# A softmax-attention and local-attention stack on one core: another order of the work within a layer's turn

### What is the reference?

```python
x = x + attn_a(layernorm(x), ...)      # causal, 16 heads of 8, three sets of weights
x = x + ffn(layernorm(x), ...)         # the stack below
x = x + attn_b(layernorm(x), ...)      # causal, with ALiBi
x = x + ffn(layernorm(x), ...)         # the stack again

# ffn: DEPTH = 6 layers, 16 heads of 64, window 32, DIM 128, hidden 341
for i in range(DEPTH):
    x = attn_layer(shift_tokens(x), Wqkv[i], q_scale[i], k_scale[i], Wo[i]) + x
    x = ffn_layer(shift_tokens(x), ln_g[i], ln_b[i], W1[i], b1[i], W2[i], b2[i]) + x

def attn_layer(x, Wqkv, qs, ksc, Wo):
    q, k, v = split(x @ Wqkv, 3)              # 3 * 1024 columns
    q = l2norm(q) * qs;  k = l2norm(k) * ksc  # norm over the 64 of a head
    q = rotary(q);  k = rotary(k)
    # a window of 32 queries sees its own and the previous 32 keys
    attn = softmax(where(mask, -max, q @ k.T * 8.0))
    return (attn @ v) @ Wo

def ffn_layer(x, g, bln, W1, b1, W2, b2):
    a, gate = split(layernorm(x, g, bln) @ W1 + b1, 2)
    return a * gelu(gate) @ W2 + b2
```

### Which lines change?

The load of the output weights waits one turn longer, and the load of the q weights moves into the turn of the k weights. TensorE's turn begins with the scores, and the value products of a tile come in the turn after. The value projection stands behind the key transposes, and the probability transposes end the turn. The waits for the scores' and the value products' inputs sit inside the last transpose of the group ahead of them. ScalarE, GpSimd and VectorE get new orders as well. No instruction is added or taken out.

```diff
--- before.py
+++ after.py
@@ -1095,16 +1095,15 @@
                                 if i == 8:
                                     sp.wait_ge(*done("tables_done", 6))
                                     load_scales(sp, L + 1)
-                                elif i == 11:
+                                elif i == 12:
                                     sp.wait_ge(*done("q_ready", TILES))
                                     load_wq(sp, L + 1)
-                                elif i == 12:
                                     sp.wait_ge(*done("k_ready", TILES))
                                     load_wk(sp, L + 1)
                                 elif i == 13:
                                     sp.wait_ge(*done("v_ready", TILES))
                                     load_wv(sp, L + 1)
-                                elif i == 17:
+                                elif i == 18:
                                     sp.wait_ge(*done("g_ready", 8))
                                     load_wo(sp, L + 1)
                                 elif i == 22:
@@ -1144,8 +1143,6 @@
                                     pe.wait_ge(*done("k_read", t))
                                 u, o = t % TILES // QT, WIN + t % QT * P
                                 for x in range(2):
-                                    if x == 1 and a == 0:
-                                        weigh_may_start(t - 4)
                                     last = nc.tensor.matmul(ps[:, x, :], xa[:, u, o:o + P],
                                                             wqk[:, a * INNER + x * CH:a * INNER + (x + 1) * CH], start=True, stop=True)
                                 last.then_inc(N["qk"[a] + "_ready"], 1)
@@ -1188,6 +1185,8 @@
                                     pe.wait_ge(*done("k_placed", t))
                                 pe.wait_ge(*done("q_unit", t + 1))
                                 for x in range(8):
+                                    if x == 7:
+                                        weigh_may_start(t - 3)
                                     last = nc.tensor.transpose(ps[:, 2 + x // 4, (x % 4) * P:(x % 4 + 1) * P],
                                                                qkn[:, 0, x * P:(x + 1) * P], ident[:])
                                 last.then_inc(N["q_turned"], 1)
@@ -1197,7 +1196,7 @@
                                     return
                                 pe.wait_ge(*done("q_placed", t + 1))
                                 pe.wait_ge(*done("k_unit", t + 1))
-                                turn_over("k", qkn[:, 1, :], (scores_may_start, t - 1))
+                                turn_over("k", qkn[:, 1, :], ())
 
                             def transpose_p(t):
                                 if not 0 <= t < tiles:
@@ -1207,13 +1206,13 @@
                                 else:
                                     pe.wait_ge(*done("p_placed", t))
                                 pe.wait_ge(*done("p_done", t + 1))
-                                turn_over("p", pn[:, :, :].rearrange("p h j -> p (h j)"), ())
+                                turn_over("p", pn[:, :, :].rearrange("p h j -> p (h j)"), (scores_may_start, t + 1))
 
                             def score(t):
 
                                 if not 0 <= t < tiles:
                                     return
-                                if not 0 <= t + 1 < tiles:
+                                if not 0 <= t - 1 < tiles:
                                     scores_may_start(t)
                                 for h in range(LH):
                                     e = 64 * (h % 2)
@@ -1240,7 +1239,7 @@
 
                                 if not 0 <= t < tiles:
                                     return
-                                if not 0 <= t + 4 < tiles:
+                                if not 0 <= t + 3 < tiles:
                                     weigh_may_start(t)
                                 for k in range(4):
                                     for w in range(4):
@@ -1333,21 +1332,21 @@
                                 last.then_inc(N["w2_ready"], 1)
 
                             for i in turns:
+                                score(i)
+                                project_qk(i + 3, 0)
+                                ln_mean(i - 1)
+                                gate(i - 1)
+                                transpose_q(i + 2)
+                                weigh(i - 1)
+                                output(i - 1)
                                 project_qk(i + 3, 1)
+                                project(i - 1)
                                 ln_variance(i - 1)
-                                project(i - 1)
                                 other(i - 1)
                                 transpose_k(i + 2)
-                                score(i + 1)
                                 project_v(i + 2)
+                                ln_spread(i)
                                 transpose_p(i)
-                                ln_mean(i)
-                                ln_spread(i)
-                                project_qk(i + 4, 0)
-                                weigh(i)
-                                gate(i)
-                                output(i)
-                                transpose_q(i + 3)
 
                         for x in range(2):
                             last = nc.tensor.matmul(ps[:, 4 + x, :], identb[:], lmask[:, 0, :].unsqueeze(1).to_broadcast([P, 8, 2 * WIN]), start=True, stop=True)
@@ -1470,19 +1469,19 @@
                                     nc.scalar.activation(gl[0:w, g, :], ps[0:w, 7, :], ACT.Gelu, bias=b1[0:w, 1, g:g + 1]).then_inc(N["gelu_done"], 1)
 
                             for i in turns:
-                                place_mask(i + 1)
-                                place_k(i + 2)
                                 deviations(i + 3)
                                 place_v(i + 2)
                                 place_p(i)
                                 square_qk(i + 4, 0)
+                                gelu(i)
                                 exponentials(i + 1)
+                                ln_square(i)
+                                square_qk(i + 4, 1)
                                 take_weighed(i)
-                                ln_square(i)
-                                gelu(i)
-                                square_qk(i + 4, 1)
                                 place_q(i + 3)
                                 ln_deviation(i)
+                                place_mask(i + 2)
+                                place_k(i + 3)
 
                         program(0, BEFORE, False)
                         with act.Fori(0, DEPTH - 1) as L:
@@ -1529,13 +1528,13 @@
                                 table(pool, a)
 
                             for i in turns:
-                                add_rotated(i + 4, 0)
-                                next_table(i + 4, 0)
+                                add_rotated(i + 3, 0)
+                                next_table(i + 3, 0)
+                                add_rotated(i + 3, 1)
+                                next_table(i + 3, 1)
+                                scale_to_unit(i + 3, 0)
+                                scale_to_unit(i + 3, 1)
                                 normalise(i + 1)
-                                add_rotated(i + 4, 1)
-                                next_table(i + 4, 1)
-                                scale_to_unit(i + 4, 0)
-                                scale_to_unit(i + 4, 1)
 
                         program(0, BEFORE, False)
                         with pool.Fori(0, DEPTH - 1) as L:
@@ -1674,20 +1673,20 @@
                                                                xb[64:P, u, o + 1:o + 1 + CH], ALU.add, ALU.add).then_inc(N["out_done"], 1)
 
                             for i in turns:
+                                sum_qk(i + 3, 1)
+                                ln_scale(i)
+                                product(i - 1)
+                                reciprocal_norms(i + 3)
+                                take_projected(i - 1)
                                 subtract_maxima(i + 1)
-                                reciprocal_norms(i + 3)
-                                ln_scale(i)
                                 ln_centre(i)
                                 rotate_qk(i + 4, 0)
-                                stream(i)
-                                sums(i + 1)
                                 sum_qk(i + 4, 0)
                                 take_weighed(i)
+                                sums(i + 1)
+                                stream(i)
                                 rotate_qk(i + 4, 1)
-                                sum_qk(i + 4, 1)
-                                product(i)
                                 ln_factors(i)
-                                take_projected(i)
 
                         program(0, BEFORE, False)
```

### What does the profiler show before the change?

The page is one execution under the profiler, slowest core; times in us unless marked ns, Lnnn a source line. Parts: engine busy times, 40 slices in busy tenths (PEclk is TensorE's granted clock), DMA queues, the critical chain, the costliest instruction groups (busy, mean ns, idle before and its releaser), DMA issues. The chain is left out here.

```text
span 4990.8 us, 164565 instructions
## 1 busy us (share of the span) xinstructions
PE 4484.2 (90%) x71292; PEld 2624.3 (53%) x71292; DVE 3691.0 (74%) x5228; ACT 3226.2 (65%) x4273; POOL 2193.2 (44%) x1271
## 2 busy tenths in 40 slices
PE   6999999968999999999999689779999999999997
PEld 2433434335666666666666334346666566666664
DVE  4877777358878887887887368268888787888884
ACT  1666666527777777776777226457777677777773
POOL 1111010036666556565655110066666565656661
PEclk6999999779999999999999669899999999999998
DMA  4221220012222222222222140112222222222221
GB/s 80 43 39 27 37 41 3 3 49 70 74 69 75 66 71 78 67 77 70 75 68 66 32 63 3 33 51 72 76 67 75 72 80 68 77 65 75 71 72 35
DMA packets 199214, 291.86 MB, mean 58 GB/s; under 512 B 53252, under 2 KB 75008, under 8 KB 197888
## 3 DMA queue, kind: packets, MB, share of 16 engines
q1 hardware_dynamic: 196744, 277.86, 22.2%
q10 hardware_dynamic: 1728, 3.15, 0.5%
HBM read 65.11 MB, written 13.63 MB: 16 GB/s over the span
## 5 line engine op out<-in xcount | busy, mean ns | idle before, releaser
L1149 PE MATMUL ps<-l_wqk,l_xa 128*128 128x512 f32 x1536 | 774.8, 628 | 122.7 <-ACT l_vrow L1423 73.2
L1371 ACT ACTIVATE l_sq<-ps 128x1024 f32<-128x1024 f32 x384 | 392.5, 1022 | 536.5 <-PE ps L1149 536.5
L691 DVE TENSOR_REDUCE a_pm<-ps 128x1 f32<-128x512 f32 (+3 forms) x912 | 566.7, 657 | 213.8 <-PE ps L585 210.2
L789 ACT ACTIVATE a_pt<-ps 128x512 f32<-128x512 f32 x864 | 482.5, 600 | 327.7 <-PE ps L591 322.5
L1513 POOL TENSOR_TENSOR l_qkn<-l_rc,l_rn 128x1024 f32<-128x1024 f32 x192 | 365.3, 1903 | 570.9 <-DVE l_rn L1583 567.3
L1505 POOL TENSOR_TENSOR l_rc<-l_rc,l_rs 128x1024 f32<-128x1024 f32 x192 | 452.9, 2359 | 295.6 <-DVE l_rs L1565 295.1
L1563 DVE TENSOR_TENSOR l_rc<-ps,l_tab 128x1024 f32<-128x1024 f32 x192 | 234.9, 1224 | 413.6 <-ACT l_sq L1371 413.6
L1565 DVE TENSOR_TENSOR l_rs<-ps,l_tab 128x512 f32<-128x512 f32 x768 | 490.5, 680 | 0.0
L1250 PEld LDWEIGHTS ps<-l_ptl,l_vw 64*64 64x64 f32 x24576 | 388.0, 136 | 188.1 <-issue 188.0
L1149 PEld LDWEIGHTS ps<-l_wqk,l_xa 128*128 128x128 f32 x1536 | 267.7, 195 | 413.5 <-issue 265.5
L1573 DVE TENSOR_REDUCE l_ss<-l_sq 128x16 f32<-128x1024 f32 x384 | 455.0, 1185 | 0.0
(11 more groups left out here) (223 smaller groups left out, 8933.7 us busy)
## 6 DMA issues: line engine op xcount, KB each, us to landing
l_vw<-l_vrow SPq DMA_DIRECT2D x1152, 128.0 KB, 2.4
l_vw<-l_vrow SPq DMA_DIRECT2D x768, 64.0 KB, 2.0
l_wqk<-in_lWqkv SPq DMA_DIRECT2D x24, 512.0 KB, 3.8
scratch<-a_parts SPq DMA_DIRECT2D x12, 768.0 KB, 4.9
a_qs<-scratch SPq DMA_DIRECT2D x72, 128.0 KB
a_ks<-scratch SPq DMA_DIRECT2D x60, 128.0 KB
l_wv<-in_lWv SPq DMA_DIRECT2D x12, 512.0 KB, 3.2
l_wo<-in_lWo SPq DMA_DIRECT2D x12, 512.0 KB, 4.1
```

Source lines behind the costliest of these rows:

```text
L691: nc.vector.tensor_reduce(to, src, AX.X, ALU.max).then_inc(s1_free, 1)
L789: nc.scalar.activation(pt[:, K % 3, n - GROUPS[k][0], :], ps[:, 3 + N2 % 3, :], ACT.Exp).then_inc(s2_free, 1)
L1149: last = nc.tensor.matmul(ps[:, x, :], xa[:, u, o:o + P], wqk[:, a * INNER + x * CH:a * INNER + (x + 1) * CH], start=True, stop=True)
L1371: nc.scalar.activation(sq[:, a, :].rearrange("p (x n) -> p x n", x=2), ps[:, 0:2, :], ACT.Square).then_inc(N["qk"[a] + "_squared"], 1)
```

### How fast was the old version?

| what | before |
| --- | --- |
| median of 3 runs | 4997.98 us |
| the profiled execution's own time | 4992.72 us |
| its span | 4990.8 us |
| TensorE (PE) busy | 4484.2 us, 90% |
| VectorE (DVE) busy | 3691.0 us, 74% |
| ScalarE (ACT) busy | 3226.2 us, 65% |
| GpSimd (POOL) busy | 2193.2 us, 44% |
| mean granted TensorE clock | 0.938 |

### What was expected?

The prediction took TensorE to bound the twelve layers. Winning 0.7 us per tile, less 0.3 to 0.4 for the value projection and 0.1 for the spread, it netted 0.25 over 192 tiles, 48 us: 4945 us, range 4865 to 5050.

### What happened to the run time?

Run time went up by 2.2%.

| what | before | changed |
| --- | --- | --- |
| median of 4 runs | 4995.33 us | 5100.49 us (5088.31 to 5128.69) |
| ratio | | 1.0216, 95% interval 1.0167 to 1.0266 |
| the profiled execution's own time | 4992.72 us | 5107.65 us |
| mean granted TensorE clock in it | 0.938 | 0.933 |

The kernel became 105 us slower; 4945 us was forecast, with 5050 as the upper bound. In the changed kernel the lines have moved by up to three: L1146 is the q and the k projection, L1161 the value projection, L1168 the transposes of k and of the probabilities, L1190 those of q, L1220 the scores, L1249 the value products, L1267 the output projection, L1297 the spread of the norm.

What follows compares the result with a forecast made beforehand.

Steps and rivals of the forecast that it cites:

- TensorE sets the pace: In the twelve layers TensorE limits the time: busy 94% in the millisecond read, against VectorE 82% and ScalarE 74%.
- 1.0 us of idle per tile: TensorE idles roughly 1.0 us in each 17.4 us tile, which is all that an order can win.
- The q projection waits for the copy of the values, and the new order ends it: TensorE's q projection waits 22.7 us over 57 tiles for the values to leave its banks; this wait was expected to go.
- the loads stay hidden: The changed weight loads were expected to stay hidden; no time was given for them.
- The mask's wait goes: The last key transpose waits 17.9 us over 57 tiles for the next scores' mask; this wait was expected to go.
- The value projection will wait for VectorE's reading of k, 0.3 to 0.4 us per tile: Right behind the key transposes, the value projection needs banks VectorE still reads for k; estimated cost 0.3 to 0.4 us per tile.
- The spread waits 0.5 us once in four tiles: The norm's spread, now in its variance's turn, waits for VectorE's factors: 0.5 us once in four tiles, 0.1 per tile.
- The rival that it named: VectorE falls behind the scores, delaying value products and k projection 1.0 us per tile: about 5075 us; slower given 0.30.
- the sum: Waits won, 0.7 us per tile, less the costs: net 0.25 us per tile over 192 tiles, 48 us.

### Why was the prediction wrong?

The main cause of the 105 us: the new orders cost 150 us, and the later load of the output weights, the other half of the change, gives 47 back. The kernel before with the loads changed alone took 4950 us against 4997; with the orders on top it takes 5100. By the lengths of a layer's turns, most of the 150 us stand in the odd ones: 46 us in the turn in which TensorE's loop jumps back, 41 us in the turn in which GpSimd also builds the next layer's tables, 43 us in the four turns with the norm, and only 20 us in the other ten.

Most of it came back when TensorE's loop was begun at the output projection instead of at the scores, GpSimd took the probabilities between q and k again instead of last, and the probability transposes were put ahead of the norm's spread. That mended kernel took 4986 us, where the kernel before took 5014 us beside it. As ratios to the kernel before, the changed kernel stands at 1.0216, the old orders with the loads changed at 0.9912, and this one at 0.9943: 136 of 152 us came back, and by the lengths of the turns 132 of 150. With the loop's beginning alone moved the ratio was 1.0145, some 35 us of it, or 41 by the turns. The remaining 94 us (5080 to 4986, on the same occasion) came with the other two edits, which were not run apart. By turns, the one with the tables fell by 6.2 and 3.7 us per layer in the two calls, the other fifteen together by 4.2 us in each.

In which turns it came back tells how far each place is shown as a cause. The turn with the jump gave back 51 us (of 46 lost), the one with the tables 42 (of 41), the ordinary ten 28 (of 20), but the four with the norm only 12 of their 43. So the jump and GpSimd's list are shown as causes; putting the probability transposes ahead of the spread mended little, and the loss in the norm's turns is mostly unexplained.

Point by point:

- The forecast was 48 us faster, with 5050 us as the slowest case; the kernel became 105 us slower. (0.25 us per tile over 192 tiles is 48 us and gives 4950 us; the forecast says 4945.)
- That TensorE sets the pace, and that little idle time was there to be won, was right. The conclusion drawn from it bounded the gain and was then used as if it bounded the loss too: 1.0 us of idle per tile is all that can be won, but any engine's list can add more.
- "The q projection waits for the copy of the values, and the new order ends it": the wait fell from 23.6 to 7.9 us in 64 tiles, but with the old order and the loads changed it was 9.4 us. It was the load that did it. The load of the output weights was waited for a turn too early, and the moves of the values, in the same queue, stood behind it; the longest of q's waits, 3.8 us where the mean was 0.7, was the sign. The prediction dismissed that half of the change in the words "the loads stay hidden"; it was worth 47 us, as much as the whole forecast gain, for another reason.
- "The mask's wait goes": right, 20.9 us in 64 tiles to none.
- "The value projection will wait for VectorE's reading of k, 0.3 to 0.4 us per tile": it begins 1.05 us after the key transposes begin in the median tile and 1.09 us in the mean, where the scores before began 0.97 us after them when the mask was there. That is about 0.1 us per tile, a third of the estimate.
- "The spread waits 0.5 us once in four tiles": 0.99 us each time (15.9 us in 16 waits), twice the estimate. It mattered little all the same: with that wait gone, and 7.4 us for the copy of k in its place, the four turns with the norm were 1.3 and 0.7 us per layer shorter in the two calls (two edits together).
- The rival that it named, VectorE late with the maxima so that the value products wait: that wait is 2.6 us in 64 tiles, 0.04 us per tile. Not the cause.
- The step that failed is the sum: it had no term for the turns that differ from the one looked at. It took its waits as an average over a stretch and its costs from one ordinary turn, and multiplied by 192. Turns with none of the odd work and no gap for instructions did get a little faster, mostly 15.0 to 15.8 us against 15.6 to 15.8 us. The losses are in the rest: the turn with the loop's jump went from 20.0 and 20.5 us (old order, loads changed) to 25.3 and 24.4 us, the one with the tables from 17.7 and 16.3 to 23.5 and 18.7 us, the four with the norm from 77.0 to 80.2 and 82.5 us.
- At the jump the old order stands well: a product of the hidden layer and the q transposes run ahead of it, and the k projection, eight instructions in 1.98 us, follows. The new order put the scores, 256 short instructions, right behind the jump. There TensorE stood still twice, 2.35 and 2.20 us, and the clock fell to half behind it.
- What the gaps and the clock cost can be estimated from the traces, over four layers of each call, against the old order with the loads changed. TensorE's idle time grew by 28.5 and 23.3 us. It ran at 1.2 GHz for 61.4 and 34.1 us instead of 13.7 and 10.2; half of the difference, 36 us, is the most that this can have cost. Its busy time grew by 37.5 and 30.9 us for the same instructions, so some 33 of these 68 us at least are not the clock. (Against the kernel before with its own loads, 26.8 us of busy time came in the second call; there the time at 1.2 GHz grew from 20.5 to 34.1 us, which makes 7 us of it at most.) In part it is the new neighbours: a q or k projection takes 1.88 us behind transposes and 1.98 us behind scores or value products. Over ten layers this makes some 65 us of idle time, at most 45 us of clock, and some 40 us or more of the rest. The half clock stands mostly in two turns: 51 of the 95.5 us in the turn with the jump, and 31 in the first call's turn with the tables; with the three places mended 17 us are left.
- GpSimd had no term either; it was 44% busy. Its new list put a task that waits for the softmax sums ahead of q's rotation, and it stood idle in front of it, for 1150.8 us over the program where it had been 150.7. In most turns this was hidden. In the turn with 5.3 us of tables, where that idle time was 6.78 us, it made TensorE wait 2.6 us for the scaled q in the second call and up to 3.8 us in the first. Building the tables last instead did not help (5109 us): the k projection then waited for q's rotation, which needs the tables.

What stays open: some 15 to 18 us, by the ratios (0.9943 and 0.9912) and by the lengths of the turns, between the mended kernel and the old order with the changed loads, and within it 32 us in the turns with the norm, which faster turns elsewhere partly hide. The medians, 4986 and 4950 us, differ by more, as the kernel before itself did, 5014 and 4997 us. Those four turns still take 1.2 and 5.2 us per layer longer. 4.4 of the 5.2 us are in two of the four turns, in which TensorE waits for instructions 0.8 to 1.1 and 2.2 to 2.8 us in every layer. Gaps for instructions ahead of and inside scores and value products make 23 us in four layers of the second call, where the old order with the changed loads has 15.6 us. Why the new order has more of them, apart from the jump, was not settled; scores and value products stand closer together in it, and no run varied that distance alone.

### What carries over to other kernels?

A loop of unlike turns is not costed by its ordinary turn: list the length of every turn of one layer first, and price the change in the odd ones (the jump, the next layer's tables and loads, the norm), since the slack of an ordinary turn doesn't exist there. When an order changes, read the list of every engine, idle ones too, for a task that waits moved ahead of one that is ready; and read every issuing queue for a wait on something that comes a turn later. Put the loop's jump where long instructions stand on both sides.

### What did the runs show of the hardware?

- A gap put down to "issue" on TensorE is a wait for instructions here: in the layers of the kernel before and of the changed one, all 147 over 0.4 us ended 1.20 to 1.70 us after a 16,384-byte packet of the instruction queue had been moved. With 128 instructions added ahead, these gaps stood in other turns; with 256 added they stood in the same ones.
- A jump back cost TensorE one gap of 1.5 to 2.6 us with long matmuls behind it and the value products not right ahead of it, one of 3.4 to 4.4 us with the value products' 256 short instructions ahead of it, and two gaps, together 3.3 to 4.9 us, with the scores' 256 behind it, also with the code moved by 128 or 256 instructions.
- Gaps of that size can cost more than their length: with 2.35 and 2.20 us of them in a row, the granted clock of the turn was 0.87, and a projection behind them took 3.78 us instead of 1.98. Behind a single gap of 2.2 us in the kernel before, the turn's clock stayed at 1.00 and the projection took 1.98 us.
